# Three sets of attention operands, two stagings, and the odd head's probabilities in the token tiles

## The edit

There are three sets of the operands in place of two, filled with constants at the start by the same loop; the high and the low part each have two stagings. The moves for pass n wait for the scores of pass n - 3, the casts for the moves of pass n - 2. Both casts of the high parts stand ahead of the exponentials of a pass, where they were behind the first and the second exponential. The order of two moves is exchanged. The probabilities of odd passes lie in `h`, `ln` and a piece of the arena, and further tiles have other places in the arena, which is smaller.

```diff
+SETS = 3
-POOL_CONSTS = 13
+POOL_CONSTS = 15
...
-        ARENA = 22528
+        ARENA = 18464
...
-        arena_r = sb("arena_r", [P, 8 * L], F32R)
-        p_t = [part(4608 * i, s_first[NS]) for i in range(2)]
-        v_all = part(9216, NT, H // 2, 2 * VW)
+        arena_r = sb("arena_r", [P, 4 * SETS * L], F32R)
+        p_even = part(0, s_first[NS])
+        idle_h, idle_ln = h[:].rearrange("p t d -> p (t d)"), ln[:].rearrange("p t d -> p (t d)")
+        p_tail = part(4608, s_first[NS] - s_first[9])
+        def probs(n, c, first=0, width=None):
+            at = s_first[c] + first
+            width = s_chunks[c][3] if width is None else width
+            if n % 2 == 0:
+                return p_even[:, at:at + width]
+            if c < 5:
+                return idle_h[:, at:at + width]
+            if c < 9:
+                return idle_ln[:, at - s_first[5]:at - s_first[5] + width]
+            return p_tail[:, at - s_first[9]:at - s_first[9] + width]
...
-        qk_hi = sb("qk_hi", [P, L], F32R)
-        qk_lo = part(18688, L).bitcast(F32R)
+        qk_hi = [part(5888 + L * i, L).bitcast(F32R) for i in range(2)]
+        qk_lo = [sb("qk_lo", [P, L], F32R)[:], part(7936, L).bitcast(F32R)]
...
             def move_parts(n):
-                b = n % B
+                to, staged = n % SETS, n % 2
                 sp.wait_ge(qk_hi_ready, 2 * n + 2)
-                if n >= B:
-                    sp.wait_ge(scores_done, (n - B) * NS + NS)
+                if n >= SETS:
+                    sp.wait_ge(scores_done, (n - SETS) * NS + NS)
...
-            for i in range(2):
-                first = 4 * i + 5
-                pool.wait_ge(pool_const, first)
+            for b in range(B):
+                for first in (0, VW + DK):
+                    pool.memset(v_all[:, b * TB:(b + 1) * TB, :, first:first + 2], 1.0).then_inc(pool_const, 1)
+            for i in range(SETS):
+                pool.wait_ge(pool_const, 2 * i + 9)
                 fill(query_lm[i], slice(DK, P), zero, L).then_inc(pool_const, 1)
                 fill(key_h1[i], slice(DK, P), zero, L).then_inc(pool_const, 1)
-                pool.wait_ge(pool_const, first + 2)
+                pool.wait_ge(pool_const, 2 * i + 11)
                 for at in MAX_AT:
                     fill(key_h1[i], slice(at, at + QT), minus_one, L).then_inc(ones_ready, 1)
                 pool.wait_ge(ones_ready, 2 * i + 2)
-                for first in (0, VW + DK):
-                    pool.memset(v_all[:, i * TB:(i + 1) * TB, :, first:first + 2], 1.0).then_inc(pool_const, 1)
...
-                if n and c == 0:
-                    act.wait_ge(rows_moved[(n - 1) % B], ((n - 1) // B + 1) * 64)
-                    act.wait_ge(scores_moved[(n - 1) % B], ((n - 1) // B + 1) * 32)
+                if n >= 2 and c == 0:
+                    act.wait_ge(rows_moved[(n - 2) % SETS], ((n - 2) // SETS + 1) * 64)
+                    act.wait_ge(scores_moved[(n - 2) % SETS], ((n - 2) // SETS + 1) * 32)
...
             def exp_head(n):
+                if n + 2 < HEADS:
+                    for c in range(2):
+                        high_parts(n + 2, c)
                 for c, (half, i, first, width) in enumerate(s_chunks):
+                    if c == 0 and n == 1:
+                        act.wait_ge(base_ready, 2)
...
-                    act.activation(p_t[n % 2][:, s_first[c]:s_first[c] + width], st[c % 2][:, before:before + width], ACT.Exp, scale=DK ** -0.5).then_inc(probs_ready, 1)
-                    if c < 2 and n + 2 < HEADS:
-                        high_parts(n + 2, c)
+                    act.activation(probs(n, c), st[c % 2][:, before:before + width], ACT.Exp, scale=DK ** -0.5).then_inc(probs_ready, 1)
```

More of the change, by code:

```diff
@@ L135, in part @@
             return view
-        arena_r = sb("arena_r", [P, 8 * L], F32R)
-        p_t = [part(4608 * i, s_first[NS]) for i in range(2)]
-        v_all = part(9216, NT, H // 2, 2 * VW)
[L143 to L152, removed]
+        arena_r = sb("arena_r", [P, 4 * SETS * L], F32R)
[12 more added lines that the diff above has]
+            return p_tail[:, at - s_first[9]:at - s_first[9] + width]
+        v_all = part(10016, NT, H // 2, 2 * VW)
+        mask_w = part(9088, HALF)
+        masked_rows = part(5376, HALF)
+        query_hh, query_lm, key_hl, key_h1 = ([arena_r[:, L * (SETS * k + i):L * (SETS * k + i + 1)] for i in range(SETS)] for k in range(4))
+        o_t = [part(at, HALF) for at in (5376, 9088)]
         tok_sel = part(0, B * L)
@@ L195, in tower @@
         acc_f = part(17048, FT, D)
-        moe_t = part(18200, FT * P)
-        wsel_t = part(19352, FT * P, rows=slice(0, E))
+        moe_t = part(2048, FT * P)
+        wsel_t = part(3200, FT * P, rows=slice(0, E))
         of = part(0, B, RES, D)
@@ L205, in tower @@
         hid_g = [part(4096 * i, FC, L) for i in range(2)]
-        acc_g = part(18464, TB, D)
+        acc_g = part(8192, TB, D)
         fwd_single = sb("fwd_single", [P, 258])
@@ L279, in tower @@
         qk_lo_ready = sem("qk_lo_ready")
-        rows_moved = [sem("rows_moved0"), sem("rows_moved1")]
-        scores_moved = [sem("scores_moved0"), sem("scores_moved1")]
+        rows_moved = [sem(f"rows_moved{i}") for i in range(SETS)]
+        scores_moved = [sem(f"scores_moved{i}") for i in range(SETS)]
         w_v_split = sem("w_v_split")
@@ L410, in move_parts @@
             def move_parts(n):
-                b = n % B
+                to, staged = n % SETS, n % 2
                 low, high = slice(0, DK), slice(DK, P)
                 sp.wait_ge(qk_hi_ready, 2 * n + 2)
-                if n >= B:
-                    sp.wait_ge(scores_done, (n - B) * NS + NS)
[L417 to L420, removed]
+                if n >= SETS:
+                    sp.wait_ge(scores_done, (n - SETS) * NS + NS)
+                sp.dma_start(query_hh[to][low, :].bitcast(F32), qk_hi[staged][low, :].bitcast(F32)).then_inc(rows_moved[to], 16)
+                sp.dma_start(query_hh[to][high, :].bitcast(F32), qk_hi[staged][low, :].bitcast(F32)).then_inc(rows_moved[to], 16)
+                sp.dma_start(key_hl[to][low, :].bitcast(F32), qk_hi[staged][high, :].bitcast(F32)).then_inc(rows_moved[to], 16)
                 sp.wait_ge(qk_lo_ready, 2 * n + 2)
-                sp.dma_start(key_hl[b][high, :].bitcast(F32), qk_lo[high, :].bitcast(F32)).then_inc(rows_moved[b], 16)
-                sp.dma_start(query_lm[b][low, :].bitcast(F32), qk_lo[low, :].bitcast(F32)).then_inc(scores_moved[b], 16)
+                sp.dma_start(key_hl[to][high, :].bitcast(F32), qk_lo[staged][high, :].bitcast(F32)).then_inc(rows_moved[to], 16)
+                sp.dma_start(key_h1[to][low, :].bitcast(F32), qk_hi[staged][high, :].bitcast(F32)).then_inc(scores_moved[to], 16)
+                sp.dma_start(query_lm[to][low, :].bitcast(F32), qk_lo[staged][low, :].bitcast(F32)).then_inc(scores_moved[to], 16)
             def load_head(hd):
@@ L541, in mask_probs @@
                 for c in diagonal:
-                    block = p_t[n % 2][:, s_first[c]:s_first[c] + P]
+                    block = probs(n, c, 0, P)
                     pool.wait_ge(probs_ready, n * NS + c + 1)
@@ L646, in high_parts @@
                 act.wait_ge(qk_done, n * 2 + c + 1)
-                if n and c == 0:
-                    act.wait_ge(rows_moved[(n - 1) % B], ((n - 1) // B + 1) * 64)
-                    act.wait_ge(scores_moved[(n - 1) % B], ((n - 1) // B + 1) * 32)
-                act.activation(qk_hi[:, cols], pj[c][:], ACT.Identity, bias=b_heads[:, n // B:n // B + 1]).then_inc(qk_hi_ready, 1)
+                if n >= 2 and c == 0:
+                    act.wait_ge(rows_moved[(n - 2) % SETS], ((n - 2) // SETS + 1) * 64)
+                    act.wait_ge(scores_moved[(n - 2) % SETS], ((n - 2) // SETS + 1) * 32)
+                act.activation(qk_hi[n % 2][:, cols], pj[c][:], ACT.Identity, bias=b_heads[:, n // B:n // B + 1]).then_inc(qk_hi_ready, 1)
             def exp_head(n):
+                if n + 2 < HEADS:
+                    for c in range(2):
+                        high_parts(n + 2, c)
                 for c, (half, i, first, width) in enumerate(s_chunks):
+                    if c == 0 and n == 1:
+                        act.wait_ge(base_ready, 2)
                     if c == 0 and n >= 2:
@@ L800, in low_parts @@
                 dve.wait_ge(qk_hi_ready, n * 2 + c + 1)
[L801 to L804, removed]
+                if n >= 2 and c == 0:
+                    dve.wait_ge(rows_moved[(n - 2) % SETS], ((n - 2) // SETS + 1) * 64)
+                    dve.wait_ge(scores_moved[(n - 2) % SETS], ((n - 2) // SETS + 1) * 32)
+                dve.scalar_tensor_tensor(out=qk_lo[n % 2][:, cols], in0=pj[c][:], scalar=b_heads[:, n // B:n // B + 1], in1=qk_hi[n % 2][:, cols], op0=ALU.add, op1=ALU.subtract).then_inc(qk_lo_ready, 1)
             def maxima(n, first, end):
@@ L830, in max_rows @@
                 dve.wait_ge(max_turned[half], n + 1)
```

(12 more changed lines are left out.)

## What the kernel has to compute

```python
qkv = x @ W_in + b_in                      # x: layer-normed tokens, (2, 1024, 128)
q, k, v = split(qkv.reshape(B, L, 8, 192)) # 8 heads of width 64
attn = einsum('bihd,bjhd->bijh', q, k) * 64 ** -0.5
attn = softmax(causal_mask(attn), axis=2)
res = einsum('bijh,bjhd->bihd', attn, v).reshape(B, L, 512)
return res @ W_out + b_out + x
```

## Baseline

| what | before |
|---|---|
| time, median of 3 runs | 774.04 us (772.01 to 776.1) |
| profiled execution: time, span | 773.8 us, 772.0 us |
| TensorE busy | 639.4 us (83%) |
| VectorE, ScalarE, GpSimd busy | 325.8, 262.8, 142.7 us |
| TensorE idle before the row products (L1151) | 76.9 us, of it 70.5 us until a DMA |
| mean granted TensorE clock | 0.917 of full speed |
| chain that ended last | PE 68%, DMA 9%, DVE 8%, SP queue 5%, POOL 4% |

### Its profile

One profiled execution on the slowest core, in us unless ns is written; L12 is line 12 of the kernel. 1 busy time (PEld: TensorE's weight loads), 2 busy tenths in 40 slices (PEclk: granted clock), 3 DMA queues, 4 the chain that ended last, 5 costly groups with the idle time before them and its releaser, 6 DMA issues.

```text
span 772.0 us, 14281 instructions
## 1 busy us (share of the span) xinstructions
PE 639.4 (83%) x5525; PEld 528.5 (68%) x5525; DVE 325.8 (42%) x1026; ACT 262.8 (34%) x490; POOL 142.7 (18%) x226
## 2 busy tenths in 40 slices
PE   4677877767887677778789787999998599999997
PEld 2554665545665555556579676898887489999997
DVE  2655544444554444455424673221227853222222
ACT  2353333222333222233334332444420444433331
POOL 9721111101111110111130151111210210111210
PEclk9897988989898898998899988999999799999999
DMA  6163223333222333322400000001000000001010
GB/s 186 32 159 71 52 53 76 87 82 86 60 50 60 83 87 82 82 64 45 113 16 1 1 1 29 27 27 55 28 28 28 0 1 1 28 29 54 27 41 28
DMA packets 26986, 39.82 MB, mean 52 GB/s; under 512 B 5081, under 2 KB 18145, under 8 KB 26882
## 3 DMA queue, kind: packets, MB, share of 16 engines
q1 hardware_dynamic: 26932, 39.07, 20.4%
HBM read 12.84 MB, written 1.05 MB: 18 GB/s over the span
## 4 chain that ended last, share of the span: by engine, by line
PE 68%; DMA 9%; DVE 8%; SPq 5%; POOL 4%; ACT 2%; issue 2%; DVEq 0%; ACTq 0%; POOLq 0%
PE bank L1335 16%; DMA arena_r<-arena 9%; PE bank L1192 8%; PE bank L1096 7%; PE bank L1177 7%; PE bank L1097 6%; PE bank L1098 6%; PE bank L1151 5%; PE bank L1178 5%; PE bank L1474 3%; SPq L420 2%; POOL arena_r L490 2%; SPq L419 1%; DVE ln L779 1%; SPq L418 1%
## 5 line engine op out<-in xcount | busy, mean ns | idle before, releaser
L659 ACT ACTIVATE arena<-bank 128x512 f32<-128x512 f32 x192 | 92.8, 493 | 237.3 <-PE bank L1178 229.8
L1335 PE MATMUL bank<-w,arena 128*128 128x128 f32 (+1 forms) x1088 | 144.8, 278 | 5.0 <-DVE arena L973 4.2
L1335 PEld LDWEIGHTS bank<-w,arena 128*128 128x128 f32 (+1 forms) x1088 | 135.9, 187 | 18.1 <-DVE arena L973 4.9
L1151 PE MATMUL bank<-arena_r 128*128 128x512 f32 (+1 forms) x192 | 80.9, 422 | 76.9 <-DMA arena_r<-arena 70.5
L819 DVE CUSTOM_DVE_ANT_0 arena<-bank,arena 128x128 f32<-128x128 f32 (+3 forms) x128 | 62.8, 490 | 132.6 <-PE bank L1151 123.4
L1151 PEld LDWEIGHTS bank<-arena_r 128*128 128x128 f32 x192 | 40.9, 214 | 98.2 <-DMA arena_r<-arena 76.3
L544 POOL TENSOR_SCALAR_AFFINE_SELECT arena<-arena 128x128 f32<-128x128 f32 x128 | 37.0, 292 | 308.7 <-ACT arena L659 307.9
L1177 PE MATMUL bank<-arena_r 128*128 128x512 f32 x192 | 85.1, 444 | 2.4 <-ACT arena L659 2.2
L1192 PEld LDWEIGHTS bank<-arena 128*64 128x64 f32 x2304 | 71.5, 138 | 11.3 <-issue 10.0
L1192 PE MATMUL bank<-arena 128*64 128x66 f32 x2304 | 77.8, 225 | 1.4 <-DVE arena L846 1.4
L704 ACT ACTIVATE arena<-bank,b 128x512 f32<-128x512 f32 (+2 forms) x96 | 51.5, 545 | 74.9 <-PE bank L1098 74.9
(11 more groups left out here) (190 smaller groups left out, 950.4 us busy)
## 6 DMA issues: line engine op xcount, KB each, us to landing
arena_r<-qk_hi SPq DMA_DIRECT2D x64, 256.0 KB, 4.3
arena_r<-arena SPq DMA_DIRECT2D x32, 256.0 KB, 4.9
w<-in_w_f SPq DMA_DIRECT2D x16, 256.0 KB, 2.8
w<-in_w_g SPq DMA_DIRECT2D x16, 256.0 KB, 2.9
inverse<-in_inverse SPq DMA_DIRECT2D x1, 896.0 KB
fwd_pair<-in_fwd_pair SPq DMA_DIRECT2D x1, 768.0 KB
w_head<-in_w_qk SPq DMA_DIRECT2D x8, 64.0 KB, 3.7
hidden<-h SPq DMA_DIRECT2D x1, 512.0 KB, 3.2
```

Source lines behind the costliest of these rows:

```text
L659: act.activation(p_t[n % 2][:, s_first[c]:s_first[c] + width], st[c % 2][:, before:before + width], ACT.Exp, scale=DK ** -0.5).then_inc(pr ...
L1151: pe.matmul(sm[m % 2][:, 0:cols], query_hh[b][:, P * j:P * (j + 1)], key_hl[b][:, HALF * c:HALF * c + cols], start=True, stop=True).then_i ...
L1335: mm = pe.matmul(bank[2 + k % RING[layer]][0:rows, 0:D], hid[:, c, P * t:P * t + rows], w2[i][:, c, :], start=(c == 0), stop=(c == FC - 1))
```

## On the chip

The edit saved 10.2% of the run time.

The changed kernel takes 694.62 us (median; 693.84 to 694.96) against 773.02 us of the kernel before in the same session: 0.898 of its time, 95% interval 0.895 to 0.902. Forecast were 697 us, range 688 to 714.

What follows compares the result with a forecast made beforehand. Each head pass was taken as bound by a serial stretch in which TensorE idles 4.73 us for the fifth queued transfer. 774 - 62 (wait) - 24 (clock) + 8 (fills) = 696, taken as 697 us, range 688 to 714.

Steps and rivals of the forecast that it cites:

- The wait: Ahead of the first row product in 14 passes: TensorE could start about 4.4 us earlier with parts there, 62 us.
- The clock: TensorE after each idle stretch: 3.5 us at clock 0.52 would take about 1.8 us; 1.7 us per pass, 24 us.
- The pass: One head pass: its 22.12 us would become about 16.0 us.
- The parts in time: Moves of the query and key parts: even at the old pace they end 14 us into a pass of 16.
- the staging would not hold the moves back: Moves of a pass: with three sets and two stagings, neither scores two heads back nor staging delays them.
- the new place of the exponentials: ScalarE, exponentials after the casts: costs nothing that TensorE waits for.
- The fills: GpSimd at the start: four more writes of about 1.9 us ahead of the inverse roots, 7.6 us, all on the path.
- the case that the transfers land no sooner: Transfers beside running engines land no sooner relative to the row product: only fills remain, 782 us; slower by over 0.5%: 0.03.

## Review

### Why the prediction was right

**The main cause.** The transfers that bring a pass's queries and keys into the operands start earlier, and land before TensorE asks for them. With two sets they had to wait for the last scores of the pass, and TensorE then waited for them, 70.5 us in 14 passes. With three sets they start as soon as the queries and keys are split, 10.4 us before those scores end, and no wait for a transfer is left. With the whole change but the transfers made to wait as before, the kernel took 757.3 us; with them early it takes 694.6, 63 us less. With the order of two transfers put back too, it took 782.4 us, so the early start and the new order together are worth 88 us, and about 8 us for filling the third set are taken off it.

**The wait, forecast 62 us.** The forecast said that the first row product of each of 14 passes could start 4.4 us earlier, when VectorE has written the maxima row. It does: the transfers are gone from the waits ahead of the row products (70.5 us on TensorE before), and 6.9 us of waiting for the maxima row stand in their place, 64 us less. Over the 13 whole passes TensorE's idle time fell by 55.6 us, where 13 x 4.4 = 57 were forecast.

**The clock, forecast 24 us.** Behind each wait the matmuls ran for 3.5 us at a granted clock of 0.52, about 1.2 of 2.4 GHz. The forecast was that this goes with the wait. The busy time of the same 2,442 matmuls fell by 27.1 us, and the clock rose from 0.87 to 1.00. That this is the clock and not another part of the change was shown on the kernel before: with 20 matmuls that nobody reads put into each wait, and the wait itself kept, the clock stayed at 1.00, the busy time of the kernel's own matmuls fell from 204.4 to 180.6 us over twelve passes (178.9 after the change), and the kernel took 755.4 in place of 774.2 us. Those 18.8 us are less than the busy time gave back, mostly because TensorE then waited more for ScalarE's exponentials (9.0 us in place of 2.2). The Trainium skill, "TensorE: Matmul & The Clock Gate", section "What's actually happening", has the lower level as the default that activity lifts; the trace agrees, with 0.52 after a wait of 4.73 us and 1.00 where the wait was filled.

**The pass, forecast 16.0 us.** It takes 16.2. The pass chosen to start from had 22.12 us, but the mean of the 13 was 293.33 / 13 = 22.6. The two errors, 0.2 and 0.4 us a pass, partly cancel, which is luck: a pass became 6.36 us shorter where 6.1 were forecast, 3 us more over 13 passes. The start and the end of the program took back about 1 us of it, and the result lies 2.4 us below the forecast.

**The parts in time.** Right, with about 6 us to spare where the forecast had 2 at the old pace. It also said that the staging would not hold the moves back. With a single staging pair the kernel took 692.9 us: the second pair is not needed for the early start. It also put the new place of the exponentials, behind the casts, at nothing. TensorE's waits for them were 2.2 us before and 7.0 after, but 9.0 in the kernel before when added matmuls kept it at full clock, so the faster TensorE accounts for the rise, and the new place does not.

**The fills, forecast 7.6 us on the path.** The inverse roots started 7.2 us later, and the kernel with the whole change but late transfers in the old order, which has all the cost and no gain, took 8.9 us more than the one before. Its 782 us are also the time that the forecast gave for the case that the transfers land no sooner. Moving the fills behind the inverse roots did not bring their cost back: the changed kernel took 692.5 us with them there, against 694.6.

**What the forecast left out.** It did not price the exchange of two moves, by which the low part of the keys leaves fourth and not fifth. While the moves are late this is worth 24 us by itself (749.2 us with that exchange as the only edit, 773.5 without). Once they are early it should give nothing: the move then leaves directly behind the part that it carries, about 12 us ahead of the product that needs it, and one issue ahead of it takes 1.2 us, where 6 us are to spare. This is argued and not shown: the early moves were run neither with the old order nor with the casts in their old place, so that of the 88 us the 63 are shown for the early start alone.

### What to carry to other kernels

When an engine waits in every pass for a staged copy, look at which buffer keeps the copy from starting: one more set of the destination was worth 63 us here (88 together with a better order of the copies), a second staging buffer nothing. Count the wait twice, once as idle time and once as the slow clock behind it: here about 56 and 27 us. And order the issues of one DMA queue by who waits first; with the copies still late, that alone gave 3%.

### What the runs showed that was not expected

The exchange of two issues shortened a wait by 1.37 us (4.73 to 3.36), which makes 19 us over 14 waits; it gave 24. With the shorter wait the clock also fell less: over the passes of the kernel with late moves in the new order it was 0.91, against 0.87 before, and the busy time of TensorE 212.5 us against 221.0. Behind a wait of 3.4 us the first 1.04 us still had 1.00, and 0.50 was reached only later; in the kernel before the stretch right behind the wait had 0.52. The rows are the passes of that run, one wait, the first stretch behind it, and a stretch 2 us later:

```profile
85.73:353.73 268.00, 212.50 (x2441) 161.57 (x2441) 138.23 (x375) 92.62 (x181) 35.32 (x116) 0.91 0.35 79
208.73:212.26 3.53, 0.17 (x1) 0.00 (x0) 0.49 (x1) 0.69 (x1) 0.00 (x0) 1.00 1.00 230
212.26:213.30 1.04, 1.04 (x5) 0.91 (x6) 0.58 (x4) 0.00 (x0) 0.00 (x0) 1.00 0.95 264
214.30:215.30 1.00, 1.00 (x5) 0.69 (x4) 0.90 (x3) 0.74 (x2) 0.29 (x1) 0.50 0.03 12
```

The fills could not be hidden beside the normalisation. With the third set's fills moved behind the inverse roots, VectorE's 16 operations took 10.78 us in place of 4.19, the longest of them 2.04 us where the median is 0.34; one fill of GpSimd takes 1.9 us. The row of that run, all operations of the line, minimum, median and maximum in ns:

```profile
L801 DVE TENSOR_SCALAR ln<-h,mv,rstd x56: 334/344/2044, 27.7 to 570.5; 128x128 f32<-128x128 f32 x56
```

In the changed kernel, where no fill runs beside them, the maximum is 551 ns. The Trainium skill, "SBUF — State Buffer", section "Who interferes with whom", says that `tensor_scalar` can take a pair of ports that VectorE shares with GpSimd, and that the one that comes second is blocked for the other's whole instruction. A maximum near the length of a fill agrees with that; no run separates it from another cause.
